# Routing in thin stages inside attention and expert steps, with deeper buffers

### Which function is being tuned?

```
x = x + attention0(layernorm(x), ctx)            # 16 heads, causal, 16 batches of 128 rows
t = layernorm(x)                                 # first half's experts: 8, top 2
logits = silu(t @ rw1 + rb1) @ rw2 + rb2
w = softmax over the two largest logits, 0 elsewhere
x = x + t + sum_e w[e] * (silu(t @ ew1[e] + eb1[e]) @ ew2[e] + eb2[e])
x = x + attention1(layernorm(x), ctx)            # rotary positions, no mask
t = layernorm(x)                                 # second half's experts: 16
logits = normed(t) @ normed(sim) - sigmoid(gates)
w = softmax over logits > 0 (the two largest where none is)
q, k, v = sum_e w[e] * (t @ proj[e])             # for q, k, v
x = x + sum_e (w[e] * attend(q, k, v)) @ proj_o[e]
```

### What was edited?

`route` is gone as a phase. A `Router` cuts its work into stages (statistics, norm, turn, up, logits, first, second, mask, exp, share, rows), by group of four batches up to the logits and by half of the batches behind them. Tables say at which attention step and which expert step each engine does which stage. Each batch's statistics are taken in attention two steps after its attention. The first half's weight splits (8 chunks) are done in attention 0's steps 5 to 12; of the second half's 16 chunks 6 in attention 1, 10 in the first group of experts. The `Fori` loops of attention and of the first experts are unrolled. The softmax of the first half becomes a power and a reciprocal. The projections' loads move from attention 0 to attention 1's steps 0 to 3. Buffers get deeper: in the experts `hw` 2 to 4, `z` 4 to 8 and 6 to 8. The attention's turned output is read from the PV bank, no longer from TQ, which the routing stages use; the output products of the second experts have two banks in place of three until the last group.

```diff
     def steps(eng, step):
-        for b in range(-1, KD):
-            step(b, b % KD)
-        with eng.Fori(1, B // KD - 1) as i:
-            ...
+        for b in range(-1, B + 2):
+            step(b, b % KD)
...
+                for i, stage in routed(b):
+                    route_act(act, r, i, stage)
...
-                        pe.wait_ge(pvc_r, t)
+                        pe.wait_ge(on_r, t)
...
-                        mm = pe.transpose(TQ[:, q * S:q * S + S], k.pve[:, par, q * S:q * S + S], k.ident[:])
-                    mm.then_inc(otr_r, 1)
+                        mm = pe.transpose(PV[:, q * S:q * S + S], k.pve[:, par, q * S:q * S + S], k.ident[:])
+                    mm.then_inc(otr_r, 1)
+                for i, stage in routed(b):
+                    if isin(b):
+                        pe.wait_ge(q1_r, b + 1)
+                    route_pe(pe, r, i, stage)
...
+                    for i, stage in routed(b):
+                        slot_read(pe, r, i, stage)
...
-RING, Z1, AHEAD, OQ = 8, 6, 3, 4
+RING, Z1, AHEAD, OQ = 8, 8, 4, 4
...
+IN_ATTENTION = (
+    {6: ((0, RSTD),), 7: ((0, NORM),), 8: ((0, TURN),), 9: ((0, UP),), 10: ((0, LOGITS), (1, RSTD)), 11: ((1, NORM),),
+     12: ((1, TURN),), 13: ((1, UP),), 14: ((1, LOGITS), (2, RSTD)), 15: ((0, FIRST), (0, FIRST_ONE), (2, NORM)),
+     16: ((2, TURN), (0, SECOND), (0, SECOND_ONE), (0, EXP)), 17: ((2, UP), (0, SHARE))},
+    {6: ((0, RSTD),), 7: ((0, NORM),), 8: ((0, TURN),), 9: ((0, LOGITS),), 10: ((1, RSTD),), 11: ((1, NORM),),
+     12: ((1, TURN),), 13: ((1, LOGITS),), 14: ((0, FIRST), (0, FIRST_ONE), (2, RSTD)),
+     15: ((0, SECOND), (0, SECOND_ONE), (2, NORM)), 16: ((2, TURN), (0, MASK)), 17: ((2, LOGITS), (0, EXP), (0, SHARE))})
+IN_FFN0 = (
+    {0: ((2, LOGITS), (3, RSTD)), 2: ((1, ROWS), (3, NORM)), 5: ((3, TURN),), 7: ((3, UP),), 9: ((3, LOGITS),),
+     11: ((1, FIRST),), 12: ((1, FIRST_ONE),), 13: ((1, SECOND),), 14: ((1, SECOND_ONE), (1, EXP))},
+    {1: ((1, SHARE),), 12: ((2, ROWS),)},
+    {2: ((3, ROWS),)}, {}, {})
+IN_FFN1 = (
+    {0: ((3, RSTD),), 1: ((1, ROWS), (3, NORM)), 4: ((3, TURN),), 6: ((3, LOGITS),), 8: ((1, FIRST),), 9: ((1, FIRST_ONE),),
+     10: ((1, SECOND),), 11: ((1, SECOND_ONE),), 13: ((1, MASK),), 14: ((1, EXP),), 15: ((1, SHARE),)},
+    {2: ((2, ROWS),), 5: ((3, ROWS),)},
+    {}, {}, {})
+SPLIT_AT = (5, 6, 7, 8, 9, 10, 11, 12)
+CHUNK, FOUR, BY_POOL_FIRST = 2, 4, 2
+LATE_LOW_AT = (4, 5, 6, 7, 8, 9, 12, 13, 14, 15)
+LAG0, LATE0, Z0 = 7, 2, 8
...
-        k.phase(lambda nc, k, a: route(nc, k, 0), a)
-        k.phase(lambda nc, k, a: experts0(nc, k), a)
+        k.phase(ffn0, a)
         k.phase(lambda nc, k, a: attention(nc, k, a, 1), a)
-        k.phase(lambda nc, k, a: route(nc, k, 1), a)
-        k.phase(experts1, a)
+        k.phase(ffn1, a)
```

More of the change, by code:

```diff
@@ L316, in step @@
                 par, p, pp = m % 2, b + 1, 1 - m % 2
-                if n == 0 and isinstance(b, int):
+                if b >= 0:
                     for dst, src, done in k.load_at.get(b, ()):
@@ L337, in _ @@
             steps(sp, step)
+            if n:
+                sp.wait_ge(r.out, 1)
+                sp.dma_start(k.wrows[0], k.wT[0][0:E1, :]).then_inc(r.rows, 16)
         @block.gpsimd
@@ L380, in step @@
                     pool.memset(r2(k.q2exp[0][:]), 0.0).then_inc(q2exp_zero[0], 1)
+                if chunk_at(b) is not None:
+                    low_chunk(pool, r, chunk_at(b), chunks[chunk_at(b)])
+                for i, stage in routed(b):
+                    route_pool(pool, r, i, stage)
             zero_pads(pool, k, pads_zero)
@@ L495, in step @@
                     dve.tensor_tensor(xt, IN[:, 128:256], xt, ALU.add).then_inc(res_r, 1)
+                if isin(t - 1):
+                    dve.wait_ge(res_r, t)
+                    batch_stats(dve, r, t - 1)
+                if b == 4 and n == 0:
+                    rows = lambda first: k.ident[:, first:first + E0].unsqueeze(2).broadcast_to([128, E0, 128])
+                    dve.tensor_tensor(k.sel0[:], rows(0), rows(E0), ALU.add).then_inc(sel_r, 1)
+                if b == 5:
+                    dve.memset(r2(k.wpad[:]) if n == 0 else k.wpad[:], 0.0).then_inc(r.padded, 1)
+                for i, stage in routed(b):
+                    if stage != LOGITS:
+                        route_dve(dve, r, i, stage)
                 if isinstance(b, int) and b == -1:
@@ L890, with __init__, sem, link @@
 BY_DVE = tuple(u for u in range(UNITS) if u not in BY_ACT)
+(RSTD, NORM, TURN, UP, LOGITS, FIRST, FIRST_ONE, SECOND, SECOND_ONE, MASK, EXP, SHARE, ROWS) = range(13)
+HB = 8
+class Router:
+    def __init__(self, k, n):
+        self.sems = []
+        def sem(s):
+            self.sems.append(k.nc.alloc_semaphore(name=f"R{n}_{s}"))
+            return self.sems[-1]
+        self.k, self.n, self.E = k, n, E1 if n else E0
+        (self.stat, self.mv, self.pchain, self.chain, self.rstd, self.t, self.tt, self.ttc, self.th, self.tl, self.hr,
+         self.hrc, self.lg, self.lgc, self.rn, self.for_exp, self.exped, self.wpad, self.turned, self.out,
+         self.kept, self.padded, self.wh, self.wl, self.rows) = map(sem, (
+            "stat", "mv", "pool_chain", "dve_chain", "rstd", "t", "tT", "tT_out", "tT_high", "tT_low",
+            "router_up", "router_silu", "logits", "logits_read", "row_norm", "for_exp", "exped", "wpad", "w_turned", "wT",
+            "x_plus_t", "wpad_zero", "w_high", "w_low", "w_rows"))
+        self.links = self.pool_links = 0
+    def link(self, dve, ins):
+        self.links += 1
+        ins.then_inc(self.chain, 1)
+        dve.wait_ge(self.chain, self.links)
+    def pool_link(self, pool, ins):
+        self.pool_links += 1
+        ins.then_inc(self.pchain, 1)
+        pool.wait_ge(self.pchain, self.pool_links)
@@ new lines, in group, with half, batch_stats, route_pool @@
+def group(g):
+    return slice(g * GT, (g + 1) * GT)
+def half(h):
+    return slice(h * HB, (h + 1) * HB)
+def batch_stats(dve, r, b):
+    k = r.k
+    dve.bn_stats(k.stat16[:, b, :], k.x[:, b, :]).then_inc(r.stat, 1)
+    dve.wait_ge(r.stat, b + 1)
+    dve.bn_aggr(k.mv16[:, b, :], k.stat16[:, b, :]).then_inc(r.mv, 1)
+def route_pool(pool, r, i, stage):
+    k, n = r.k, r.n
+    if stage == RSTD:
+        at = group(i)
+        v, rn = k.rstd16[:, at], k.rn[:, 0, at]
+        pool.wait_ge(r.mv, GT * (i + 1))
+        r.pool_link(pool, pool.tensor_scalar(v, k.mv16[:, at, 1], EPS, None, ALU.add))
+        pool.tensor_tensor(v, v, k.mhalf[:, 0:GT], ALU.pow).then_inc(r.rstd, 1)
+        if n:
+            pool.wait_ge(r.rstd, i + 1)
+            r.pool_link(pool, pool.tensor_tensor(rn, v, v, ALU.mult))
+            r.pool_link(pool, pool.tensor_tensor(rn, rn, k.mv16[:, at, 1], ALU.mult))
+            r.pool_link(pool, pool.tensor_scalar(rn, rn, float(D), TINY, ALU.mult, ALU.max))
+            pool.tensor_tensor(rn, rn, k.mhalf[:, 0:GT], ALU.pow).then_inc(r.rn, 1)
+    if stage == TURN and n == 0:
+        pool.wait_ge(r.ttc, i + 1)
+        pool.wait_ge(r.th, i + 1)
+        pool.tensor_tensor(k.tl[i][:], k.tT[0][:], r2(k.th[i][:]), ALU.subtract).then_inc(r.tl, 1)
+    if stage == EXP and n == 0:
+        pool.wait_ge(r.for_exp, i + 1)
+        first = k.top[:, 2, half(i)]
+        pool.tensor_tensor(first, k.ebase[:], first, ALU.pow).then_inc(r.exped, 1)
@@ new lines, in route_act @@
+def route_act(act, r, i, stage):
+    k, n = r.k, r.n
+    if stage == TURN:
+        act.wait_ge(r.tt, GT * (i + 1))
+        if n == 0:
+            after(act, r.hr, i)
+            after(act, r.tl, i)
+        act.activation(k.tT[i if n else 0][:], r.TR[:], ACT.Copy).then_inc(r.ttc, 1)
+        if n == 0:
+            act.activation(k.th[i][:], r.TR[:], ACT.Copy).then_inc(r.th, 1)
+    if stage == UP and n == 0:
+        act.wait_ge(r.hr, i + 1)
+        after(act, r.lg, GT * i)
+        act.activation(k.silu[:], r.LG[:], ACT.Silu, bias=k.rb1[:]).then_inc(r.hrc, 1)
+    if stage == EXP and n:
+        act.wait_ge(r.for_exp, i + 1)
+        ex = k.ex[:, half(i), :]
+        act.activation(ex, ex, ACT.Exp).then_inc(r.exped, 1)
+    if stage == ROWS:
+        act.wait_ge(r.turned, i + 1)
+        act.activation(k.wT[i][:], r.TR[:], ACT.Copy).then_inc(r.out, 1)
@@ new lines, in route_pe @@
+def route_pe(pe, r, i, stage):
+    k, n, E = r.k, r.n, r.E
+    if stage == TURN:
+        for t in range(GT):
+            pe.wait_ge(r.t, i * GT + t + 1)
+            pe.transpose(r.TR[:, t * S:t * S + S], k.tn[:, t, :], k.ident[:]).then_inc(r.tt, 1)
+    if stage == UP and n == 0:
+        pe.wait_ge(r.ttc, i + 1)
+        after(pe, r.lgc, i)
+        pe.matmul(r.LG[:], k.rw1[:], k.tT[0][:], start=True, stop=True).then_inc(r.hr, 1)
+    if stage == LOGITS:
+        pe.wait_ge(r.ttc if n else r.hrc, i + 1)
+        rows = k.tT[i] if n else k.silu
+        for t in range(GT):
+            pe.matmul(r.LG[:, t * E:(t + 1) * E], rows[:, t * S:t * S + S], k.sn[:] if n else k.rw2[:], start=True, stop=True)\
```

(149 more changed lines are left out.)

543 lines of the change are left out of this document (237 added, 306 removed).

### Where does the old version spend its time?

The page is one execution under the profiler, slowest core; times in us unless marked ns, Lnnn a source line. Parts: engine busy times, 40 slices in busy tenths (PEclk is TensorE's granted clock), DMA queues, the critical chain, the costliest instruction groups (busy, mean ns, idle before and its releaser), DMA issues. The chain is left out here.

```text
span 777.6 us, 12923 instructions
## 1 busy us (share of the span) xinstructions
PE 607.9 (78%) x3539; PEld 456.5 (59%) x3554; DVE 434.5 (56%) x1018; ACT 367.1 (47%) x766; POOL 411.6 (53%) x636
## 2 busy tenths in 40 slices
PE   1689899863599999768888888441599999999854
PEld 0466666631467877446666665241387878878642
DVE  2557676529534444366767675437363566566455
ACT  1256666533477777425656566511233344344421
POOL 2346666427257877654545452293364556566332
PEclk9889999965689999857979899655799999999977
DMA  3363234500000000012222222000643322320000
GB/s 85 78 201 95 73 78 133 172 15 1 0 1 0 2 0 0 7 34 59 72 57 71 64 66 55 11 0 2 195 136 95 109 73 66 120 78 31 1 14 14
DMA packets 55941, 45.93 MB, mean 59 GB/s; under 512 B 7296, under 2 KB 46224, under 8 KB 54992
## 3 DMA queue, kind: packets, MB, share of 16 engines
q1 hardware_dynamic: 55888, 45.30, 20.5%
HBM read 27.32 MB, written 1.18 MB: 37 GB/s over the span
## 5 line engine op out<-in xcount | busy, mean ns | idle before, releaser
L1087 POOL TENSOR_TENSOR z_low<-hw,z_high 128x512 fp32r<-128x512 f32 x64 | 82.2, 1295 | 86.1 <-ACT z_high L1169 81.1
L923 POOL TENSOR_TENSOR z_low<-hw,z_high 128x512 fp32r<-128x512 f32 x64 | 82.7, 1293 | 34.7 <-ACT z_high L961 32.8
L447 DVE TENSOR_REDUCE negm<-bank 128x4 f32<-128x512 f32 x128 | 82.4, 683 | 16.4 <-PE bank L519 15.4
L1169 ACT ACTIVATE z_high<-hw 128x512 fp32r<-128x512 f32 x64 | 40.1, 635 | 101.3 <-DVE hw L1121 98.7
L896 PE MATMUL bank<-z_high,proj_high 128*128 128x512 f32 x192 | 77.6, 404 | 12.4 <-POOL z_low L1087 9.6
L392 ACT ACTIVATE pt<-bank 128x512 f32<-128x512 f32 x128 | 69.8, 595 | 33.7 <-PE bank L526 33.4
L950 DVE TENSOR_TENSOR hw<-hs,bank 128x512 f32<-128x512 f32 x64 | 44.0, 688 | 64.6 <-POOL z_low L923 47.7
L897 PE MATMUL bank<-z_high,proj_low 128*128 128x512 f32 x192 | 76.9, 400 | 0.0
L1121 DVE TENSOR_TENSOR hw<-tT,wb 128x512 f32<-128x512 f32 x64 | 57.2, 919 | 33.5 <-POOL z_low L1087 19.3
L898 PE MATMUL bank<-z_low,proj_high 128*128 128x512 f32 x192 | 75.5, 393 | 0.0
L526 PE MATMUL bank<-q2exp,kd 128*128 128x512 f32 x128 | 56.0, 490 | 18.2 <-ACT pt L392 10.5
(11 more groups left out here) (205 smaller groups left out, 1424.4 us busy)
## 6 DMA issues: line engine op xcount, KB each, us to landing
wb<-wrows SPq DMA_DIRECT2D x64, 256.0 KB, 3.4
kexp<-kd SPq DMA_DIRECT2D x128, 64.0 KB, 2.1
q2exp<-q SPq DMA_DIRECT2D x128, 64.0 KB, 2.1
proj<-in_proj SPq DMA_DIRECT2D x3, 1024.0 KB, 5.3
ctxc<-in_ctxT SPq DMA_DIRECT2D x32, 64.0 KB, 2.0
ew<-in_ew SPq DMA_DIRECT2D x2, 1024.0 KB
x_res<-in_x SPq DMA_DIRECT2D x1, 1024.0 KB, 4.9
proj_o<-in_proj SPq DMA_DIRECT2D x1, 1024.0 KB, 5.8
```

The costliest lines, as they stand in the source:

```text
L447: dve.tensor_reduce(k.negm[:, par, PER * q:PER * q + PER], SC[q % 2][:].rearrange("p (h s) -> p h s", s=S), AX.X, ALU.max, negate=True).th ...
L923: eng.tensor_tensor(k.zl[v % Z][:], k.hw[v % 2][:], r2(k.zh[v % Z][:]), ALU.subtract).then_inc(low_r, 1)
L1087: pool.tensor_tensor(k.zl[v % Z][:], k.hw[v % 2][:], r2(k.zh[v % Z][:]), ALU.subtract).then_inc(low_r, 1)
```

### How long did it take before?

| what | value |
|---|---|
| time, median of 3 runs | 779.02 us (777.1 to 783.38) |
| the profiled execution's own time | 779.61 us |
| span of the profiled execution | 777.6 us |
| mean granted TensorE clock | 0.875 |
| PE busy | 607.9 us (78%) |
| VectorE (DVE) busy | 434.5 us (56%) |
| GpSimd (POOL) busy | 411.6 us (53%) |
| ScalarE (ACT) busy | 367.1 us (47%) |

### What did the forecast say?

At the two stage changes a serial chain, not an engine's work, was taken to bound the kernel. 779 us less 71 removed from the gaps plus 25 charged for moved work gave 733 us, range 712 to 757.

### What happened to the run time?

Change in run time: -2.7%.

The kernel took 756.19 us (median of 4 runs, 754.31 to 762.67) beside 778.06 us for the kernel before on the same chip: a ratio of 0.973, 95% interval 0.966 to 0.979. That is 22 us gained where 46 were forecast. The profiled execution took 762.67 us, the longest of the four, with a span of 760.9 us; a second profile of the same changed kernel, further down, had a span of 755.4 us.

A forecast was written before the change was run, and what follows sets the result against it.

The forecast's parts named there:

- moved matmuls: Transposes, router products and weight turns on TensorE: 7 us in first attention, 5 in second, 6 and 4 in expert stages.
- another few: Splits and norms on GpSimd and VectorE, in-order engines whose waits join the step's ring, cost another few us.
- What the gaps would give: Gaps between attention and experts, 43.6 and 58.1 us, shrink to about 10 and 20 us: 33 + 38 = 71 removed.
- first product: Second half's gap: product put at 551.64 us, 10.9 us after the last copy to wpad; part of the 20 us left.
- I charge 25 us in all: Whole cost of the moved work in attention and expert stages, TensorE's work plus splits, norms and waits: 25 us.
- That VectorE is slowed beside GpSimd: In the gaps, VectorE's small operations stand beside GpSimd's weight splits: one compare 4.15 us, an identical one later 0.42.
- the way to the other side: Some 24 routing attention steps each grow 4 us: 96 against 71 saved, hence 804 us; slower by over 1% 0.04.
- Deeper buffers: Deeper buffers bring little where TensorE is full; no size given.

The follow-up runs named there:

- the three edits: Changed kernel with the second half's choice moved later, router SiLU and bias left out for three groups, and fourth group re-timed: 736.84 us, ratio 0.942.

### Why was the prediction right in sign and wrong in size?

**The main cause.** The change took 84 us out of the two gaps between attention and experts and paid 62 of them back inside the attention and expert stages, where the forecast had 25. The moved matmuls cost about what the forecast gave them, 24 us. The rest, about 38 us, is what it had at "another few": routing operations stood in the in-order queues of ScalarE, VectorE and GpSimd ahead of a tile that TensorE needed, TensorE stood still 25.7 us longer, and the remaining 12 us or so, an estimate, go with its clock, which fell to half speed for 4 to 8 us behind most of the stops looked at. Edits show this cause for about 22 us (9.0, 6.2 and 6.8 in the three stages below) and the late weight splits on GpSimd for another 6.4; the other 10 or so are read from traces alone. Three edits that keep every matmul and take such stops away (one of them leaves out the router's SiLU for three groups) brought the kernel from 757.7 to 736.8 us. That this is near the forecast's 733 us is chance: with the three edits the gaps gave 83.5 us and the stages took back 42.1, where the forecast had 71 and 25.

**What the gaps would give: right, a little low.** The forecast left 10 us and 20 us of the two gaps (43.6 and 58.1 us) and counted 71 us removed. Measured were 6.4 and 11.5 us left, 83.8 us removed. (The "first product" that it put at 551.64 us is VectorE's; TensorE's first came at 554.39.) It is by this luck that the measured 756 us still lies within the forecast's 712 to 757: with 71 us removed and 61.6 paid back it would have been about 769.

**What is paid back: the step that failed.** "I charge 25 us in all" measured 61.6 us. The forecast priced TensorE's moved matmuls at 22 us (7, 5, 6 and 4 in the first attention, the second, and the two expert stages) and gave the splits, the norms and the waits of the in-order engines "another few", about 3. The 22 held: where the mean clocks are nearly equal, TensorE was busy longer than before by 7.7 us in ten steps of the first attention (without the router's SiLU), 5.5 in the second attention, 6.2 in the first half's experts (with the three edits, clock 0.97 against 0.98) and 4.5 in the second half's first group (with the three edits), 24 us in all, an estimate. The "few" failed: the other 38 us of the 61.6. By stage:

- First attention, 16.5 us longer. Leaving out the router's SiLU, and with it two swaps of ScalarE's function table in the steps that matter, made the stage 11.2 us shorter, 9.0 of them behind the place where the edit begins to act. The forecast had no term for the swap. A load took 1.28 us and was needed twice for each SiLU that stands between exponentials. The Trainium skill, "ScalarE: Activation LUTs", section "What ACT_TABLE_LOAD costs", gives about 1.28 us for the load, and the trace agrees; the drain of 1.38 us that it adds isn't seen here, the SiLU starts 0.02 us after the load.
- First half's experts, 16.9 us longer. Doing the fourth group's normalisation ahead of the first tile and cutting one choice stage in two took 6.2 us off.
- Second half's first expert group, 15.9 us longer. Moving VectorE's choice of experts behind the copy that frees TensorE's bank took 6.8 us off; taking the ten late weight splits off GpSimd as well took another 6.4 us off, but the second attention, where they were put instead, became 13.3 us longer.
- Second attention, 8.8 us longer. No edit took this apart; by the trace 5.5 us are TensorE's busy time at the same mean clock and 3.3 us are standstill.

**That VectorE is slowed beside GpSimd** was in the forecast as a cost of the gaps and as a part of the way to the other side, not as a term of the sum. It was at work: a 128x128 operation with two inputs in SBUF took 1.25 us beside GpSimd's subtractions and 0.29 us in GpSimd's pause, and such operations were part of the queue that held the bank's copy back while TensorE stood still for 8.1 us. The Trainium skill, "SBUF — State Buffer", section "Who interferes with whom", says that such a VectorE operation contends with a GpSimd instruction that reads SBUF, and that the shared port pair behind this is an exclusive lock; these two durations agree.

**The way to the other side**, 4 us for each attention step that takes routing, came in part: in the first attention the two steps with the swap took 11.1 and 13.6 us (12.2 and 10.8 in the second profile) where they had taken 7.6 and 9.0, while the first two steps with a weight split took 8.0 to 8.1 where they had taken 7.6.

**Deeper buffers** were expected to bring little, and no stage became shorter; they were not tested by themselves.

Open: why the clock falls behind one stop and not behind another, and with it the size of the clock's share; and what the weight splits cost in the second attention, whose time ran from 179.9 to 185.6 us in profiles with the same operations there.

### What carries over to other kernels?

When work is moved out of a serial gap into a full stage, its price on the full engine can be right and still be the smaller part. Price it also by the queue in which it stands: what is behind it there, who waits for that, and whether the wait ends later than the slack. Chains of small dependent operations belong behind the copy that frees the bottleneck's buffer, a function from another table not between two uses of the first, and a stop of the matmul engine may cost more than its length, through the low clock that can follow it. An engine that looks half idle over a stage may still set its pace, and moving its work to another stage can move the cost with it.

### What did the runs show of the hardware?

- Behind stops of TensorE as short as 1.7 us the granted clock fell from 1.00 to 0.50, and 4 to 8 us passed before it was back at 1.00. At the low level 512-column products started 0.43 us apart instead of 0.23.
- It did not fall behind every stop: ahead of 34.5 us TensorE stood still for 2.64 us in the run without the router's SiLU, and the clock was 1.00 from 28 to 40 us; in the changed kernel's first profile the stop at the same place took 2.87 us, and the clock was 0.50 from 34 to 38 us.
- Profiles of one kernel differ by stage: the same first attention ended at 186.1, 188.1, 188.8, 188.8 and 193.6 us in five profiles in which its operations were the same. TensorE was busy 145.9 us in the shortest and 150.8 in the longest, at a mean clock of 0.95 and 0.89.
- GpSimd's power on a 128x4 tile took 1.04 us, and 2.77 us where VectorE's normalisation and multiplications ran beside it.
